# Attention of a small vision tower: image pairs in two 64-row halves in place of groups of three images

### What does this kernel compute?

```python
h = tok(x)                                   # patches to tokens, class token in front: [16, 37, 256]
n = layernorm(h)
q, k, v = heads(n @ Wq.T), heads(n @ Wk.T), heads(n @ Wv.T)      # 16 heads of 16
q, k = rotate(q), rotate(k)
scores = einsum('bhqd,bhkd->bhqk', q, k) * 16 ** -0.5
attn = softmax(where(causal, -inf, scores))
h = h + einsum('bhqk,bhkd->bhqd', attn, v).merged() @ Wo.T
h = h + spectral_ffn(layernorm(h))           # a dense 256x256 product once its weights are folded
h = h + gated_conv_block(layernorm(h))       # in_proj, grouped conv, gate, layernorm, fc, out
h = h + experts(layernorm(h))                # 16 experts, 2 for each token
```

### Which lines change?

Attention runs over eight pairs of images, eight heads at once: 16 units. The scores of the two images of a pair stand in two halves of the partitions that begin at 0 and 64, 37 rows of each used, and hold only an image's own keys: 8 x 37 = 296 columns. The mask is one matmul of depth 37 with the mask as the weights. The probabilities have their keys padded from 37 to 64, so that one turning of 128x128 takes two heads of both images, and the turned halves hold one head of the pair each. The values are projected for each image by itself, the even heads to rows 0 to 36 and the odd heads to rows 64 to 100, and lie per image with depth 128 and zeros between; so one product per image and pair of heads takes the place of one per head. The sums are always VectorE's. The values move to the buffer of expert 0, whose load now waits for the last product with the values, and the attention's output takes the place of the normalised input.

```diff
@@ -57,10 +57,13 @@
-ATT = [(h * HALF + o, n) for h in range(2) for o, n in ((0, 111), (111, 111), (222, 74))]
-UNITS = [(t, b) for t in range(len(ATT)) for b in range(4)]
-AW = 111
-PAIRW = 3 * HD
+DUOS = IMAGES // 2
+UNITS = [(t, m) for t in range(DUOS) for m in range(DB)]
+KEYS = 64
+VGROUPS = 4
+SPLITS = [[(0, range(0, 2))], [(0, range(2, 5))], [(0, range(5, 8))], [(1, range(0, 2))], [(1, range(2, 5))],
+          [(1, range(5, 8))]]
+VIMAGES = IMAGES // VGROUPS
...
@@ -201,14 +198,15 @@
-        sc = patchm[0:AW, 0:8 * AW].rearrange("p (x n) -> p x n", x=2)
-        pr = patchm[0:AW, 8 * AW:24 * AW].rearrange("p (x n) -> p x n", x=4)
-        prT = patchm[0:AW, 24 * AW:32 * AW].rearrange("p (x n) -> p x n", x=2)
+        nsc = HPB * SEQ
+        sc = patchm[:, 0:2 * nsc].rearrange("p (x e n) -> p x e n", x=2, e=HPB)
+        prT = patchm[:, 2 * nsc:4 * nsc].rearrange("p (x a i n) -> p x a i n", x=2, a=HPB // 2, i=2)
+        pr = patchm[:, 4 * nsc:4 * nsc + 4 * HPB * KEYS].rearrange("p (x e n) -> p x e n", x=4, e=HPB)
         res = patchm[:, 0:IB * TOKENS].rearrange("p (k n) -> p k n", k=IB)
         base = patchm[:, 0:RT * D].rearrange("p (t c) -> p t c", t=RT)
 
 
-        vals = spec[0:AW, 0:len(ATT) * HEADS // 2 * PAIRW].rearrange("p (t a n) -> p t a n", t=len(ATT), n=PAIRW)
+        vals = wexp[:, 0, :].rearrange("p (i a n) -> p i a n", i=IMAGES, n=2 * HD)
@@ -230,7 +228,7 @@
-        oT = cen[:, 2:4, :]
+        oT = xn
@@ -248,14 +246,14 @@
-        maskb = sb("maskb", [AW, 4, AW], BF16)
+        maskb = sb("maskb", [SEQ, P], BF16)
         trib = sb("trib", [P, P], BF16)
         onesb = sb("onesb", [P, P], BF16)
         tri16b = sb("tri16b", [EXPERTS, EXPERTS + 1], BF16)
         slots16b = sb("slots16b", [EXPERTS, RT * EXPERTS], BF16)
-        smax = sb("smax", [AW, 3, 4])
-        psums = sb("psums", [AW, 2, 4])
-        rden = sb("rden", [AW, 2, 4])
+        smax = sb("smax", [P, 3, HPB])
+        psums = sb("psums", [P, 2, HPB])
+        rden = sb("rden", [P, 2, HPB])
...
@@ -404,10 +403,11 @@
-            for e in range(4):
-                if e == 1:
-                    sp.wait_ge(v_full, VNUM["score", len(UNITS) - 1] + 1)
+            sp.wait_ge(v_full, VNUM["score", len(UNITS) - 1] + 1)
+            for e in (1, 2, 3):
                 load_expert(e)
+            sp.wait_ge(pv_done, len(UNITS))
+            load_expert(0)
@@ -450,8 +450,9 @@
-            pool.wait_ge(v_full, VNUM["spec_m", 1] + 1)
             nc.gpsimd.memset(vals, 0.0).then_inc(vals_zero, 1)
+            pool.wait_ge(a_full, ANUM["tok", 1, DB - 1] + 1)
+            nc.gpsimd.memset(pr[:, :, :, SEQ:KEYS], 0.0).then_inc(pads_zero, 1)
@@ -459,14 +460,13 @@
-            pool.wait_ge(a_full, ANUM["v", len(ATT) - 1] + 1)
+            pool.wait_ge(a_full, ANUM["v", VGROUPS - 1] + 1)
             nc.gpsimd.memset(hpad, 0.0).then_inc(hpad_zero, 1)
 
             for u in range(len(UNITS)):
-                n = ATT[UNITS[u][0]][1]
                 pool.wait_ge(sums_ready, u + 1)
-                p4 = pr[0:n, u % 4, 0:4 * n].rearrange("p (a q) -> p a q", a=4)
-                nc.gpsimd.tensor_tensor(p4, p4, rden[0:n, u % 2, :].unsqueeze(2).to_broadcast([n, 4, n]), ALU.mult
+                p8 = pr[:, u % 4, :, 0:SEQ]
+                nc.gpsimd.tensor_tensor(p8, p8, rden[:, u % 2, :].unsqueeze(2).to_broadcast([P, HPB, SEQ]), ALU.mult
@@ -646,26 +646,34 @@
-                for t in range(3 * h, 3 * h + 3):
-                    c0, n = ATT[t]
-                    linear(("v", t), fill(("v", t))[0:n, 0:D], [xn[:, k, c0:c0 + n] for k in range(DB)],
-                           [attnw[:, 2, k, :] for k in range(DB)])
+                for g in range(2 * h, 2 * h + 2):
+                    b = fill(("v", g))
+                    for i in range(VIMAGES):
+                        c0 = (VIMAGES * g + i) * SEQ
+                        for k in range(DB):
+                            for x in range(2):
+                                mm = nc.tensor.matmul(b[KEYS * x:KEYS * x + SEQ, i * P:(i + 1) * P],
+                                                      xn[:, k, c0:c0 + SEQ], attnw[:, 2, k, x * P:(x + 1) * P],
+                                                      start=k == 0, stop=k == DB - 1, skip_group_check=True)
+                    mm.then_inc(a_full, 1)
 
             pe.wait_ge(bf16_consts, 2)
             for u in range(len(UNITS) + 4):
                 if u < len(UNITS):
-                    t, four = UNITS[u]
-                    c0, n = ATT[t]
-                    if four % 2 == 0 and t in (0, 3):
-                        pe.wait_ge(k_split, 2 * (t // 3) + four // 2 + 1)
-                        pe.wait_ge(q_ready, 2 * (t // 3) + four // 2 + 1)
+                    t, m = UNITS[u]
+                    if t in (0, DUOS // 2):
+                        pe.wait_ge(k_split, 2 * (2 * t // DUOS) + m + 1)
+                        pe.wait_ge(q_ready, 2 * (2 * t // DUOS) + m + 1)
                     b = fill(("score", u))
-                    nc.tensor.matmul(b[0:n, 0:4 * n].rearrange("p (a q) -> p a q", a=4), identb[0:n, 0:n],
-                                     maskb[0:n, :, 0:n], start=True, stop=False)
-                    m, e = four // 2, 4 * (four % 2)
-                    nc.tensor.matmul(b[0:n, 0:4 * n].rearrange("p (a q) -> p a q", a=4), qT[:, m, c0:c0 + n],
-                                     kheads[:, m, e:e + 4, c0:c0 + n],
-                                     start=False, stop=True).then_inc(v_full, 1)
+                    nc.tensor.matmul(b[:, 0:nsc].rearrange("p (e n) -> p e n", e=HPB), maskb[:, :],
+                                     identb[0:SEQ, 0:SEQ].unsqueeze(1).to_broadcast([SEQ, HPB, SEQ]),
+                                     start=True, stop=False, skip_group_check=True)
+                    for x in range(2):
+                        c0 = (2 * t + x) * SEQ
+                        mm = nc.tensor.matmul(b[KEYS * x:KEYS * x + SEQ, 0:nsc].rearrange("p (e n) -> p e n", e=HPB),
+                                              qT[:, m, c0:c0 + SEQ], kheads[:, m, :, c0:c0 + SEQ],
+                                              start=False, stop=True, skip_group_check=True)
+                    mm.then_inc(v_full, 1)
@@ -683,28 +691,25 @@
-                    n = ATT[UNITS[w][0]][1]
                     b = fill(("pt", w))
                     pe.wait_ge(probs_normal, w + 1)
-                    for a in range(4):
-                        mm = nc.tensor.transpose(b[0:n, a * n:(a + 1) * n], pr[0:n, w % 4, a * n:(a + 1) * n],
-                                                 ident[0:n, 0:n])
+                    for a in range(HPB // 2):
+                        mm = nc.tensor.transpose(b[:, a * P:(a + 1) * P],
+                                                 pr[:, w % 4, 2 * a:2 * a + 2, :].rearrange("p e n -> p (e n)"), ident)
                     mm.then_inc(a_full, 1)
                 if 0 <= u - 4 < len(UNITS):
                     w = u - 4
-                    t, four = UNITS[w]
-                    n = ATT[t][1]
+                    t, m = UNITS[w]
                     pe.wait_ge(a_read, ANUM["pt", w] + 1)
-                    if four == 0 and t >= 2:
+                    if m == 0 and t >= 2:
                         pe.wait_ge(o_ready, t - 1)
 
-                    for a in range(4):
-                        pair, odd = 2 * four + a // 2, a % 2
-                        m, at = pair // 4, 32 * (pair % 4)
-                        mm = nc.tensor.matmul(obank[t % 2][at:at + 32, m * n:(m + 1) * n],
-                                              vals[0:n, t, pair, odd * HD:odd * HD + 2 * HD],
-                                              prT[0:n, w % 2, a * n:(a + 1) * n],
-                                              start=not odd, stop=bool(odd))
+                    for x in range(2):
+                        for a in range(HPB // 2):
+                            at = 2 * HD * a
+                            mm = nc.tensor.matmul(obank[t % 2][at:at + 2 * HD, (2 * m + x) * SEQ:(2 * m + x + 1) * SEQ],
+                                                  vals[:, 2 * t + x, HPB // 2 * m + a, :], prT[:, w % 2, a, x, :],
+                                                  start=True, stop=True, skip_group_check=True)
@@ -718,7 +723,7 @@
-            pe.wait_ge(o_ready, 6)
+            pe.wait_ge(o_ready, DUOS)
@@ -1031,43 +1036,38 @@
-                for t in range(3 * m, 3 * m + 3):
-                    n = ATT[t][1]
-                    values = take(("v", t))[0:n, 0:D].rearrange("p (a x d) -> p a x d", x=2, d=HD)
-                    nc.scalar.activation(vals[0:n, t, :, 0:HD], values[:, :, 0, :], ACT.Copy)
-                    nc.scalar.activation(vals[0:n, t, :, 2 * HD:3 * HD], values[:, :, 1, :], ACT.Copy
-                                         ).then_inc(a_read, 1)
+                for g in range(2 * m, 2 * m + 2):
+                    b = take(("v", g))
+                    for x in range(2):
```

(74 more changed lines are left out.)

### What does the profiler show before the change?

How to read it: one execution, slowest core, us unless ns; L and a number is a source line. 1 busy time by engine, 2 the same in 40 slices (tenths; PEclk the granted TensorE clock), 3 DMA queues, 4 the chain that set the end, 5 groups by cost and what they waited for, 6 DMA issues and landing times.

```text
span 343.2 us, 9003 instructions
## 1 busy us (share of the span) xinstructions
PE 301.3 (88%) x3115; PEld 200.2 (58%) x3115; DVE 189.1 (55%) x461; ACT 127.7 (37%) x372; POOL 113.0 (33%) x124
## 2 busy tenths in 40 slices
PE   4999899999999999999998847999999999998500
PEld 3767576766666677777777643555555555554300
DVE  0202959688873774534341564666667666665430
ACT  1014076687775135024432501333434433333000
POOL 0000213434456000204100037777777772000550
PEclk9999999699999999999998555999999999999555
DMA  7998000000008980000048201797978789620250
GB/s 242 377 411 302 2 0 1 2 1 2 2 1 301 400 295 2 0 0 0 2 159 317 84 9 29 243 359 263 303 268 278 215 291 329 226 89 22 55 151 10
DMA packets 25595, 51.83 MB, mean 151 GB/s; under 512 B 9201, under 2 KB 14223, under 8 KB 25311
## 3 DMA queue, kind: packets, MB, share of 16 engines
q1 hardware_dynamic: 22974, 48.06, 39.4%
q0 software_dynamic: 2592, 3.38, 3.9%
HBM read 46.26 MB, written 5.18 MB: 150 GB/s over the span
## 4 chain that ended last, share of the span: by engine, by line
PE 77%; DVE 11%; issue 3%; POOL 3%; DMA 2%; ACT 2%; SPq 0%; DVEq 0%; ACTq 0%; POOLq 0%
PE bank L552 23%; PE bank L900 15%; PE bank L918 13%; PE bank L666 5%; PE bank L704 3%; DVE rstd L1160 3%; PE bank L690 3%; PE bank L595 3%; POOL mid L518 2%; PE bank L782 2%; PE bank L663 2%; PE bank L908 2%; PE bank L785 1%; PE bank L889 1%; DMA mid<-in_spec_c 1%
## 5 line engine op out<-in xcount | busy, mean ns | idle before, releaser
L500 POOL DMA_INDIRECT front<-x_rows,source x66 | 63.6, 963 | 53.9 <-DVEq L1412 34.1
L900 PE MATMUL bank<-wexp,keym 128*32 128x256 f32 x592 | 41.0, 395 | 3.2 <-DVE bias L1446 1.1
L552 PE MATMUL bank<-flows,front 128*128 128x296 f32 x144 | 38.9, 416 | 2.4 <-DVE rot L1203 1.1
L918 PE MATMUL bank<-wexp,keym 128*32 128x256 f32 x592 | 39.9, 386 | 0.0
L1126 ACT ACTIVATE keym<-keym 128x256 f32<-128x256 f32 x52 | 21.7, 417 | 45.9 <-DVE keym L1458 41.7
L552 PEld LDWEIGHTS bank<-flows,front 128*128 128x128 f32 x144 | 26.8, 190 | 12.5 <-DVE rot L1203 1.6
L1432 DVE STREAM_TRANSPOSE keym<-keym 128x64 f32<-128x64 f32 x53 | 13.0, 246 | 31.1 <-PE bank L900 21.3
L900 PEld LDWEIGHTS bank<-wexp,keym 128*32 128x32 f32 x592 | 17.5, 111 | 21.5 <-DVE keym L1455 7.9
L469 POOL TENSOR_TENSOR mid<-mid,rden 111x444 f32<-111x444 f32 (+1 forms) x24 | 20.3, 844 | 25.1 <-DVE rden L1244 25.0
L1458 DVE TENSOR_TENSOR keym<-keym,bias 128x256 f32<-128x256 f32 x52 | 22.2, 427 | 7.4 <-DVE keym L1455 0.2
L1438 DVE COPY keym<-bank 128x256 f32<-128x256 f32 x53 | 22.1, 418 | 1.6 <-PE bank L918 1.6
(11 more groups left out here) (185 smaller groups left out, 523.3 us busy)
## 6 DMA issues: line engine op xcount, KB each, us to landing
wexp<-in_experts SPq DMA_DIRECT2D x12, 2048.0 KB
front<-in_experts SPq DMA_DIRECT2D x2, 2048.0 KB, 9.1
mid<-in_experts SPq DMA_DIRECT2D x2, 2048.0 KB, 8.4
slot_rows<-zerot SPq DMA_DIRECT2D x1, 2176.0 KB, 23.3
mid<-in_patches SPq DMA_DIRECT2D x2, 888.0 KB, 9.2
slot_rows<-flows SPq DMA_DIRECT2D x53, 32.0 KB
front<-x_rows,source POOLq DMA_INDIRECT x66, 6.2
front<-in_inproj_w SPq DMA_DIRECT2D x1, 1024.0 KB
```

The lines of the kernel that those rows point to most:

```text
L500: nc.gpsimd.indirect_dma_start(out=xs[:, n, :], out_offset=None, in_=x_chunks, in_offset=bass.IndirectOffsetOnAxis(source[:, n:n + 1], 0)) ...
L552: mm = nc.tensor.matmul(dst, l, r, start=k == 0, stop=k == len(pairs) - 1)
L900: mm = nc.tensor.matmul(up_bank[j * SUB:(j + 1) * SUB, 0:CH], xsT_now[:, k * SUB:(k + 1) * SUB], w1[:, k, j * CH:(j + 1) * CH], start=k == ...
L918: mm = nc.tensor.matmul(part_bank[j * SUB:(j + 1) * SUB, 0:D], hidT[:, m * SUB:(m + 1) * SUB], w2[:, m, :], start=x == 0, stop=x == HB // ...
```

### How fast was the old version?

| | |
|---|---|
| median of 3 runs | 347.1 us (343.57 to 348.95) |
| profiled execution: its own time / its span | 344.97 us / 343.2 us |
| mean granted TensorE clock, share of full | 0.915 |
| TensorE matmuls | 301.3 us, 88%, 3115 instructions |
| VectorE | 189.1 us, 55% |
| ScalarE | 127.7 us, 37% |
| GpSimd | 113.0 us, 33% |
| DMA | 51.83 MB, mean 151 GB/s |
| chain that ended last, by engine | PE 77%, DVE 11%, issue 3%, POOL 3%, DMA 2%, ACT 2% |
| of it the attention's lines | L666 5%, L704 3%, L690 3%, L663 2% |

### Did it help?

Faster: a run takes 3.3% less time than it did.

| | before | after |
|---|---|---|
| median, us | 346.27 (343.57 to 348.95, 4 runs) | 334.25 (332.83 to 335.43, 4 runs) |
| ratio to before, 95% interval | 1 | 0.9667 [0.9625, 0.9709] |
| span of the profiled execution, us | 343.2 | 331.0 |
| mean granted TensorE clock | 0.915 | 0.912 |
| TensorE busy, us | 301.3 | 288.9 |

What follows compares the result with a forecast made beforehand. TensorE was taken to set the attention loop's pace: 347.1 us, minus 9 in the units, plus 2, chiefly for the value projection, gives about 340 us. The range was 333 to 348 us.

Steps and rivals of the forecast that it cites:

- 9 us less in the units: Attention loop: 24 units of about 43 us become 16 of 2.1 to 2.2 us, 34 us in all.
- 2 more in the value projection: Ahead of the attention loop: plus 1 to 1.5 us twice, some hidden behind the key rotation; +2 in the sum.
- TensorE, not VectorE, is what bounds the loop: Attention loop: TensorE sets the pace; VectorE, at about 1.6 us a unit, doesn't bind.
- The overlap of two 64-row halves: Scores and value projection: halves overlapping give scores of 0.50 us a unit and about 3.8 us of projection instead of 6.9.
- The way to 353 us: Attention loop: halves run one after the other, scores 1.0 us a unit (plus 8), values plus 6; slower outcome given 0.14.
- the price of the products with the values: Attention unit: 16 short passes at 0.065 us each, 1.04 us, somewhat less if 37 columns help.
- Scores at 0.50: Attention unit: four 296-column passes of 0.25 us, 0.50 us if the two 64-row halves overlap.
- turning at 0.45: Attention unit: the turning scales from 0.39 us by 128/111 to 0.45 us.
- After the loop: Stages after attention: expert 0 loads early enough and their work is unchanged, so the gain should reach the end.

### Why the gain was larger than forecast

**Main cause.** TensorE sets the pace of the attention loop, and the change shortened its work: 16 units of 1.72 us in place of 24 of 1.66 to 1.99. In the chain of waits the products with the values fell from 10.9 to 3.8 us over the loop, the scores from 17.5 to 11.1 and the masks from 7.1 to 3.9; the turning rose from 9.1 to 9.8. The loop became 15.3 us shorter, started 3.3 us later, and 12.0 us reached the end: 346.27 to 334.25 us. The forecast had 9 us less in the units and 2 more in the value projection; the units came out 16.0 us shorter (44.7 to 28.7 us, bias and output products left out).

**TensorE, not VectorE, is what bounds the loop: right, and shown.** With the softmax's sums taken away the kernel before took 344.83 us against 345.04, ratio 1.0005. The changed kernel without them kept its pace of 1.72 us, and VectorE waited 8.3 us for scores instead of 1.1; its median was 331.72 us, and why it was lower by 2.4 us is open. VectorE's 1.58 us a unit leaves only 0.14, so that by this estimate a cheaper unit on TensorE will soon meet it.

**The overlap of two 64-row halves, named as the doubtful term: it is there.** The scores cost 0.63 us a unit; with query weights 128 wide, which can't stand side by side, they cost 1.20 and the kernel 339.98 us. The way to 353 us, the halves one after the other, didn't come about. The Trainium skill, "TensorEngine Tiling (Array Packing)", section "When to Use Tiling", says that weights of 64 columns allow twofold column tiling and weights of 32 fourfold; the runs agree, also for 37 columns with their results at partitions 0 and 64. In the value projection the order of issue decides: with the matmuls of the two halves in turn a half of the tokens takes 3.62 us, with 16 passes of one half ahead of 16 of the other 5.90.

**The step that failed: the price of the products with the values.** The forecast took the 0.065 us that one of 8 passes cost before and gave it to each of 16 shorter ones, 1.04 us a unit, which treats it as a cost of the pass; it allowed "somewhat less if 37 columns help", without a size. It measured 0.27 us, 12 us less over 16 units. What is paid is the columns that one 32-column strip has to stream. Before, a unit used two strips with 4 passes of 111 columns each, 444 columns; now it uses four with 4 passes of 37, 148 columns. Besides the columns a unit pays about 0.15 us. With the products lengthened to 148 columns, number of passes unchanged, the values rose to 0.64 us a unit and the kernel to 337.97: 0.37 us for 444 columns more, 0.83 ns a column. The trace of the kernel before could have warned: there the 8 passes took 0.51 us for 111 tokens and 0.39 for 74, so that a pass was not at a fixed price. The Trainium skill, "TensorEngine Tiling (Array Packing)", section "Instruction Overhead", gives each matmul an overhead of about 60 cycles, so that one of 1 column takes as long as one of 60; that is 25 ns at 2.4 GHz, an estimate. Here the 16 passes of a unit come 17 ns apart on four strips, and the 8 matmuls that they make up 34 ns apart. So it isn't a floor for the spacing of passes on different strips; for whole float32 matmuls these numbers don't contradict it.

**Two smaller terms were too low.** Scores at 0.50 came out at 0.63 us, turning at 0.45 at 0.59, together 0.27 us a unit or 4.3 us over the loop, and they hid part of the error above. It was luck that the errors went opposite ways: the values' alone would have put the time near 328 us by the forecast's own sum, outside its range. Scores and turning both follow instructions of another tile shape, that is, of another width or depth in the array. Where the scores were made full-width, the turning behind them fell to 0.44 us, the price that was forecast; so 0.15 us of it comes from what stands ahead of it.

**The value projection: right in the sum.** Plus 1 to 1.5 us was forecast for each half of the tokens, less what hides, 2 in all; the trace shows 1.9 us for both together. The loop started 3.3 us later all the same: 1.0 us was lost before the projections, from a cause that stays open, and 0.3 in the products around them.

**After the loop: right.** Expert 0 arrives in time although it loads later, and from the end of the loop to the end of the span it is 234.6 us before and 234.4 after.

### What carries over to other kernels?

Price narrow matmuls by strips: add up the columns that each 32-column strip (or 64-column half) of TensorE has to stream in a stage, take the busiest one at the rate of a full-width pass, and add a little for each change of tile shape. Then spread the work over all the strips, with neighbours in the order on different ones where the passes are long. And where two engines stand within a tenth of each other, take work away from one and look at the pace before saying which sets it.

### What did the runs show of the hardware that was not expected?

- A change of tile shape seems to cost 0.11 to 0.21 us on TensorE's chain: a full-width turning of 4 x 128 columns takes 0.44 us behind full-width work and 0.59 behind half-width scores; the half-width scores take 0.63 for two passes of 296 columns in each half, 0.49 by the rate; the values 0.27 for 148 columns a strip, 0.12 by the rate. The largest, 0.21, is that of full-width scores behind the mask of depth 37: 1.20 us, 0.99 by the rate. The changed unit has four such changes, by this estimate roughly a third of its 1.72 us. The turning's was switched off by a run. The kernel before shows another: its mask of 444 columns took 0.19 us in the first units, behind scores 111 columns wide, and 0.33 behind the 32-column products with the values. For the rest it is an estimate from the rates. In the kernel before, and then the turning at 0.44 us in the changed one, behind a full-width product:

```profile
57.19 0.19 PE bank L663
71.64 0.33 PE bank L663
```

```profile
94.22 0.44 PE bank L697 x4
```

- The order of the short products with the values didn't matter (four passes in a row to one strip 334.07 us, strips in turn 334.25 us), while that of the longer passes of the value projection did (5.90 us against 3.62).
- The granted clock fell to about half of full (1.2 of 2.4 GHz) during or right behind 32 passes of bias products with one moving column each, in the kernel before and in the changed one (0.51 from 63.39 to 69.65 us, 0.56 from 67.10 to 72.23), and both paid for it in the first units: scores 1.48 instead of 0.76 us, and 1.14 instead of 0.63. In the kernel with the value projection's halves apart the fall came later, and the loop was 1.5 us shorter. The bias products aren't needed for a fall: in the kernel with the lengthened products of the values the clock also stood at 0.50 from 46 to 48 us, well ahead of them. Neither the cause of the fall nor its cost was tried by itself.
